# A routed feed-forward layer on one core: two graphs per pass over all weight groups, instead of three, four and one

## The chip, the cores and the metric

The kernel runs on one core of one Trainium2 chip. The metric is the time of one execution on the device in microseconds (us); less is better. The median of three runs of the kernel before is 833.08 us (832.43 to 836.71).

## The reference

Four graphs of 1024 rows. Each row of `x` (1024 wide) gets a two-layer graph attention result added; the kernel computes that result in the form its fixed-size masks allow, as rows of a list that each row of `x` picks by an index. Then comes the routed feed-forward part, which the change concerns:

```python
xn = layernorm(x)                       # [4, 1024, 1024]
logits = xn @ Wr + br
weights, idx = top_k(logits, 128)       # 128 tokens of each graph
tokens = sort(idx)
fx = xn[tokens]                         # [4, 128, 1024]
h = gelu(fx @ W1 + b1)                  # W1 [1024, 4096]
out_l = h @ W2 + b2                     # W2 [4096, 1024]
xn[tokens] += softmax(weights) * out_l
return x + xn
```

All in float32; the kernel writes each matrix operand as a high and a low part and takes three products (high-high, high-low, low-high).

## The kernel before, in words

For each graph b the attention layers come first (layer 0: PE at L951; layer 1: L1000). Its rows go to DRAM (`layer_rows`). POOL then adds them to the eight tiles of `x1` by gathers (`pool_x1`, L233), DVE takes the statistics of each tile (`dve_tile`, L245 and L247), turns them into logits (`dve_norm`, L265 to L280), counts ranks (`dve_rank`, L321) after PE has spread the logits (`pe_spread`, L300), and builds a one-hot matrix (L334) by which PE picks the 128 tokens (`pe_pick`, L342). ACT writes the base result of each tile (`act_base`, L287), SP stores it (`sp_base`, L293). POOL gathers the token rows (L473, L484, L496), ACT normalises them (L542), PE transposes them (`pe_turned`, L554), ACT and DVE make the high and the low part `fxT` (L562, L570).

The feed-forward part (`make_ffn`) runs in passes. The 4096 hidden features are eight groups of four chunks of 128 (`FG = 4`, `NGRP = 8`). A pass has an up half: for each chunk j, 24 products (L746) of a 128 x 128 weight block with the columns of the pass's graphs, 128 columns per graph; then gelu (L698), the high part (L700) and the low part (L627). And a down half: for each graph and each half of the 1024 outputs one block of 12 products of 512 columns (L728), which DVE adds to `acc` (L651 in the first pass of a graph, L654 later). Weights of each pass come from DRAM as eight pieces of 512 KB (SP: `sp_up` L440, `sp_down` L447); ACT makes the high part (w1: L672, w2: L692), DVE the low part (w1: L579, w2: L613). w1's split parts have two buffers, w2's one per chunk; a raw buffer is loaded again when its low part has been made.

The passes of before: 0 to 2 take graphs 0, 1 and 2 (384 columns), 3 to 7 all four (512 columns), 8 to 10 graph 3 alone with groups 0 to 2 again (128 columns): 11 passes. Graph 3's statistics, ranks, tokens and transposes are interleaved in passes 0 to 2, since graph 3 is ready last. The bounds and the verdict, which say whether the list form of the attention may be used, stand in passes 3 and 4 (`dve_bounds`, `dve_bound_sums`, `dve_verdict`), the softmax over the tokens' weights in pass 3. Rows are updated (L659) and scattered (L510) for graphs 0 to 2 in pass 7, for graph 3 in the last.

Order is written by hand: each engine has its own list, and `beside(e, p, at)` is called in pass p after chunk `at` (0 to 3) or after block `at - FG`. Every engine runs its list strictly in order, and so do SP's and POOL's queues. In the down half of a pass other than the first, DVE makes two low parts of the next pass's w1 before it adds the first block:

```python
            if not first and not (isinstance(p, int) and p == PASSES - 1):
                for j in range(2):
                    w1_low(e, (p + 1) * FG + j, j, False)
            for r, (b, h) in enumerate(blocks_of(p)):
                ...
                e.wait_ge(down_made, downs(p) + r + 1)
```

and PE may start block r (from 2 on) when block r - 2 has been added.

## Time and profile before

| | |
|---|---|
| median of three runs | 833.08 us (832.43 to 836.71) |
| the profiled execution | 827.65 us |
| its span, first to last instruction | 825.8 us |
| mean granted TensorE clock | 0.950 |
| PE busy | 668.0 us (81%) |
| DVE busy | 548.3 us (66%) |
| ACT busy | 336.8 us (41%) |
| POOL busy | 162.6 us (20%) |
| DMA | 143.38 MB, mean 174 GB/s |

The profile is of one execution. PE is the matrix engine, DVE, ACT and POOL the vector, scalar and general engines, SP issues most DMAs. A busy share is an average over stages. The recorded duration of a product is longer than the distance to the next one, since products are pipelined; the spacing of starts is what a stream of them costs.

### The profile page before, as it was taken

The numbers are of one execution on the slowest core, as the hardware profiler recorded it, in microseconds if no ns is written. First come the engines' busy times: TensorE is split into PE (matmuls) and PEld (weight loads), VectorE is DVE, ScalarE is ACT, GpSimd is POOL, SyncE is SP. The second block draws the span as 40 slices with busy tenths as digits, with TensorE's granted clock in tenths as the row PEclk, the third lists the DMA queues.
The fourth block names the chain that finished last, engine by engine and source line by source line (L and its number), as shares of the span: only waits on it lengthen the run. The fifth ranks groups of instructions, "written<-read, shape, count | busy, mean of one in ns | idle before, by whom it ended". The sixth has DMA issues, their size and how long they took to land.

```text
span 825.8 us, 9543 instructions
## 1 busy us (share of the span) xinstructions
PE 668.0 (81%) x3280; PEld 553.3 (67%) x3280; DVE 548.3 (66%) x1091; ACT 336.8 (41%) x566; POOL 162.6 (20%) x139
## 2 busy tenths in 40 slices
PE   0005778968997699969599697798989999999994
PEld 0004667746786578847598587686868888787994
DVE  8877797979976886787369846445452524345673
ACT  4535454554653264334344425161321505041561
POOL 0336132474605700611330000200000000001000
PEclk9999998979999899998799899899999999999998
DMA  8933077476289637989995606751331405052750
GB/s 269 313 131 115 30 243 264 166 158 162 102 288 262 151 128 282 250 234 369 372 232 198 230 1 210 274 154 52 102 102 49 135 23 175 25 158 98 229 180 29
DMA packets 94088, 143.38 MB, mean 174 GB/s; under 512 B 7634, under 2 KB 67154, under 8 KB 94036
## 3 DMA queue, kind: packets, MB, share of 16 engines
q1 hardware_dynamic: 84308, 115.44, 41.5%
q0 software_dynamic: 9728, 27.30, 14.4%
q8 instruction: 26, 0.43, 0.2%
q14 instruction: 26, 0.21, 0.1%
HBM read 115.42 MB, written 27.30 MB: 173 GB/s over the span
## 4 chain that ended last, share of the span: by engine, by line
PE 45%; DVE 27%; issue 12%; DMA 7%; ACT 4%; POOL 3%; SPq 0%; POOLq 0%; DVEq 0%; ACTq 0%
PE ps L746 17%; PE ps L728 15%; PE ps L1000 7%; DVE bn L245 3%; DVE ps L247 3%; PE ps L951 3%; DVE top_at L1039 3%; DVE top L1038 2%; DMA layer_rows<-y 2%; POOL x L233 2%; DVE diag L321 1%; DVE hT_lo L981 1%; ACT exp L964 1%; PE ps L300 1%; DMA fx<-layer_rows,token 1%
## 5 line engine op out<-in xcount | busy, mean ns | idle before, releaser
L746 PE MATMUL ps<-fxT_hi,fw_hi 128*128 128x512 f32 (+2 forms) x352 | 122.0, 347 | 3.5 <-DVE fxT_lo L570 2.5
L746 PE MATMUL ps<-fxT_hi,fw_lo 128*128 128x512 f32 (+2 forms) x352 | 121.4, 345 | 0.0
L746 PE MATMUL ps<-fxT_lo,fw_hi 128*128 128x512 f32 (+2 forms) x352 | 121.3, 345 | 0.0
L728 PE MATMUL ps<-fw_hi,hid_hi 128*128 128x512 f32 x256 | 105.1, 411 | 17.2 <-DVE fx L654 13.8
L1000 PE MATMUL ps<-w_hi,hT_hi 128*128 128x512 f32 x256 | 106.9, 417 | 0.0
L728 PE MATMUL ps<-fw_hi,hid_lo 128*128 128x512 f32 x256 | 103.6, 405 | 0.0
L728 PE MATMUL ps<-fw_lo,hid_hi 128*128 128x512 f32 x256 | 102.9, 402 | 0.0
L1000 PE MATMUL ps<-w_lo,hT_hi 128*128 128x512 f32 x256 | 102.8, 402 | 0.0
L1000 PE MATMUL ps<-w_hi,hT_lo 128*128 128x512 f32 x256 | 102.4, 400 | 0.0
L692 ACT ACTIVATE fw_hi<-fw 128x1024 fp32r<-128x1024 f32 x44 | 46.1, 1049 | 135.5 <-PE ps L728 135.5
L654 DVE TENSOR_TENSOR fx<-fx,ps 128x512 f32<-128x512 f32 x56 | 38.1, 686 | 79.5 <-PE ps L728 79.2
L579 DVE TENSOR_TENSOR fw_lo<-fw,fw_hi 128x1024 fp32r<-128x1024 f32 x44 | 52.9, 1220 | 52.9 <-ACT fw_hi L672 52.9
L233 POOL DMA_INDIRECT x<-layer_rows,index x32 | 54.5, 1704 | 101.3 <-DMA layer_rows<-y 67.4
L746 PEld LDWEIGHTS ps<-fxT_hi,fw_hi 128*128 128x128 f32 x352 | 67.0, 190 | 11.0 <-issue 1.9
L672 ACT ACTIVATE fw_hi<-fw 128x1024 fp32r<-128x1024 f32 x44 | 45.5, 1053 | 70.2 <-PE ps L746 52.6
L746 PEld LDWEIGHTS ps<-fxT_lo,fw_hi 128*128 128x128 f32 x352 | 67.0, 190 | 6.4
L728 PEld LDWEIGHTS ps<-fw_hi,hid_hi 128*128 128x128 f32 x256 | 49.4, 193 | 32.5 <-DVE fx L654 16.9
L746 PEld LDWEIGHTS ps<-fxT_hi,fw_lo 128*128 128x128 f32 x352 | 66.9, 190 | 6.4
L1010 ACT ACTIVATE y<-ps,minus 128x512 f32<-128x512 f32 x32 | 22.0, 688 | 97.5 <-PE ps L1000 97.3
L613 DVE TENSOR_TENSOR fw_lo<-fw,fw_hi 128x1024 fp32r<-128x1024 f32 x44 | 53.8, 1222 | 10.5 <-ACT fw_hi L692 9.4
L510 POOL DMA_INDIRECT out_dram<-x,token x4 | 3.9, 974 | 287.4 <-DVE x L659 287.4
L951 PE MATMUL ps<-cxT_hi,w_hi 128*128 128x256 f32 x128 | 41.8, 327 | 22.7 <-DVE cxT_lo L929 18.4
(225 smaller groups left out, 1297.6 us busy)
## 6 DMA issues: line engine op xcount, KB each, us to landing
fw<-in_L_ffn_W_dram SPq DMA_DIRECT2D x88, 512.0 KB, 4.6
xa<-in_x_dram SPq DMA_DIRECT2D x32, 512.0 KB, 4.8
x<-in_x_dram SPq DMA_DIRECT2D x8, 2048.0 KB, 11.7
out_dram<-x SPq DMA_DIRECT2D x32, 512.0 KB, 5.3
layer_rows<-y SPq DMA_DIRECT2D x16, 512.0 KB, 4.5
x<-in_L_xattn_W_dram SPq DMA_DIRECT2D x8, 512.0 KB, 7.3
cs<-in_ctx_dram SPq DMA_DIRECT2D x16, 256.0 KB, 3.6
y<-in_L_xattn_W_dram SPq DMA_DIRECT2D x2, 512.0 KB, 7.7
```

What stands on the lines that cost most here:

```text
L233: e.indirect_dma_start(out=s.x1[:, t], out_offset=None, in_=rows, element_offset=first, in_offset=bass.IndirectOffsetOnAxis(ap=index_of(b) ...
L245: s.v.inc(e.bn_stats(s.bn[:, t, h], s.x1[:, t, h * HALF:(h + 1) * HALF]))
L247: s.v.inc(e.tensor_tensor_reduce(out=s.products, in0=s.x1[:, t], in1=s.wr[:], scale=1.0, scalar=0.0, op0=ALU.mult, op1=ALU.add, accum_out= ...
L579: e.tensor_tensor(w1s[1][:, j % 2], w1[:, j], w1s[0][:, j % 2].bitcast(F32), ALU.subtract).then_inc(w1_lo, 1)
L613: e.tensor_tensor(w2s[1][:, j], w2[:, j], w2s[0][:, j].bitcast(F32), ALU.subtract).then_inc(w2_lo, 1)
L654: e.tensor_tensor(part, part, ps[:, 2 + r % 2], ALU.add).then_inc(added, 1)
L672: e.activation(w1s[0][:, j % 2], w1[:, j], ACT.Copy).then_inc(w1_hi, 1)
L692: e.activation(w2s[0][:, j], w2[:, j], ACT.Copy).then_inc(w2_hi, 1)
L728: ins = e.matmul(ps[:, 2 + r % 2], hids[w][:, j, b * P:(b + 1) * P], w2s[x][:, j, h * HALF:(h + 1) * HALF], start=(j == 0 and n == 0), sto ...
L746: ins = e.matmul(ps[:, j % 2, at], w1s[w][:, j % 2, kk], fxT[x][:, kk, at], start=(kk == 0 and i == 0), stop=(kk == KD - 1 and i == 2))
L951: ins = e.matmul(ps[:, c % 2, 0:GROUP], w0s[w][:, kk, c * P:(c + 1) * P], cxT[x][:, kk], start=(kk == 0 and i == 0), stop=(kk == KI - 1 an ...
L1000: ins = e.matmul(z, hT[w][:, u, kk, r * P:(r + 1) * P], w1s[x][:, kk, cols], start=False, stop=(kk == KD - 1 and i == 2))
```

## The change

`FIRST = 2`: passes 0 to 7 take graphs 0 and 1 over all eight weight groups, passes 8 to 15 graphs 2 and 3 over all eight again. So there are 16 passes of 256 columns, each with four down blocks. PE's first pass waits for the transposed graphs 0 and 1 only; graph 2 is summed, normalised and transposed in the down half of pass 0. Graph 3: x half 1 is loaded behind pass 1's weights; POOL gathers tiles 0 to 3 when w2's last chunk of pass 0 is there and tiles 4 to 7 when w1's last chunk of pass 1 is there; statistics in passes 1 to 3, norms in 3 and 4, ranks in 4 to 6, the pick in 6, tokens and transposes in 7. ACT's base tiles go to the ends of passes 4 and 5, SP's stores to passes 6 and 7. The softmax moves to pass 7, the bounds to 8, the verdict to 9. Passes 0 to 9 and the last are written out for every engine, 10 to 14 are a loop.

The diff, changed lines with the lines that place them:

```diff
...
-EARLY = 3
+FIRST = 2
...
-    def pool_x1(e, b):
+    def pool_x1(e, b, tiles=range(NT)):
 
...
-        for t in range(NT):
+        for t in tiles:
             if t % (NT // 2) == 0:
...
-    PASSES = NGRP + EARLY
+    PASSES = 2 * NGRP
...
     def early(p):
-        return isinstance(p, int) and p < EARLY
-
-    def late(p):
-        return isinstance(p, int) and p >= NGRP
+        return isinstance(p, int) and p < NGRP
...
     def graphs_of(p):
-        return range(0, B - 1) if early(p) else range(B - 1, B) if late(p) else range(B)
+        return range(0, FIRST) if early(p) else range(FIRST, B)
...
     def downs(p):
-        if early(p):
-            return p * (2 * (B - 1))
-        if late(p):
-            return 2 * B * NGRP - 2 * EARLY + 2 * (p - NGRP)
-        return p * (2 * B) - 2 * EARLY
+        return p * (2 * FIRST)
...
     def chunk_of(p, j):
-        return (p - NGRP if late(p) else p) * FG + j
-
-    def passes(e, turn, unrolled):
-
-        for p in range(unrolled):
+        return p * FG + j if early(p) else p * FG + (j - NF)
+
+    def passes(e, turn):
+
+        for p in range(NGRP + 2):
             turn(p)
-        with e.Fori(unrolled, NGRP - 1) as p:
+        with e.Fori(NGRP + 2, PASSES - 1) as p:
             turn(p)
-        for p in range(NGRP - 1, PASSES):
-            turn(p)
+        turn(PASSES - 1)
...
     def sp_first_down(e, js):
...
-    f.sp_first_down, f.sp_bias_down, f.w2_in = sp_first_down, sp_bias_down, w2_in
+    f.sp_first_down, f.sp_bias_down, f.w1_in, f.w2_in = sp_first_down, sp_bias_down, w1_in, w2_in
...
             if beside and isinstance(p, int):
...
-        passes(e, turn, EARLY + 1)
+        passes(e, turn)
...
     def turned_bank(q):
-        return (0, 1, 5, 6, 2, 3, 5, 6)[q]
+        return q if q < 2 else 5 + q % 2
...
     def pe_turned(e, b):
...
+        if b >= 2:
+            e.wait_ge(fx_lo, 2 * b)
...
         def turn(p):
...
-            full = isinstance(p, int) and p == EARLY
+            full = isinstance(p, int) and p == NGRP - 1
...
             for r, (b, h) in enumerate(blocks_of(p)):
-                if first and r in (3, 4):
-                    w1_low(e, FG + r - 3, r - 3, False)
+                if first and r >= 2:
+                    w1_low(e, FG + r - 2, r - 2, False)
...
-                if isinstance(p, int) and p == (EARLY if b == B - 1 else 0):
-                    if r == 0 or b == B - 1:
+                if isinstance(p, int) and p in (0, NGRP):
+                    if r == 0:
                         e.wait_ge(bias_in, 16)
-                        e.wait_ge(fx_turned, 2 * (b + 1) if b == B - 1 else 2 * (B - 1))
+                        e.wait_ge(fx_turned, 2 * FIRST if first else 2 * B)
...
-                if h and isinstance(p, int) and p == (PASSES - 1 if b == B - 1 else NGRP - 1):
+                if h and isinstance(p, int) and p in (NGRP - 1, PASSES - 1):
                     e.wait_ge(added, downs(p) + r + 1)
...
                 if beside and isinstance(p, int):
...
-        passes(e, turn, EARLY + 2)
+        passes(e, turn)
...
     def w1_high(e, p, j, first=False):
...
-                if isinstance(p, int) and p == EARLY and j == 2:
+                if isinstance(p, int) and p == NGRP - 1 and j == 2:
                     e.wait_ge(wl_soft, 1)
...
-        passes(e, turn, EARLY + 1)
+        passes(e, turn)
...
         def turn(p):
...
-            full = isinstance(p, int) and p == EARLY
+            full = isinstance(p, int) and p == NGRP - 1
...
-                if full and j == 0:
+                if isinstance(p, int) and p == NGRP and j == 0:
                     e.wait_ge(fx_lo, 2 * B)
...
-        e.wait_ge(fx_lo, 2 * (B - 1))
-        passes(e, turn, EARLY + 2)
+        e.wait_ge(fx_lo, 2 * FIRST)
+        passes(e, turn)
...
-            f.sp_first_down(e, (0, 1))
+            f.sp_first_down(e, (0,))
...
+            f.sp_first_down(e, (1,))
+            f.sp_bias_down(e)
...
-            s.sp_x(e, B - 1, halves=(1,))
-            f.sp_bias_down(e)
...
             def beside(e, p):
-                if p == EARLY - 1:
-                    for t in range(NT):
+                if p == 1:
+                    s.sp_x(e, B - 1, halves=(1,))
+                if p in (6, 7):
+                    for t in range((p - 6) * NT // 2, (p - 5) * NT // 2):
                         s.sp_base(e, B - 1, t)
             f.sp(e, beside)
...
         def gpsimd(e):
-            def x1(b):
+            def x1(b, next_weights=None):
 
...
-                s.pool_x1(e, b)
+                s.pool_x1(e, b, range(NT // 2))
+                if next_weights:
+                    e.wait_ge(next_weights, 32)
+                s.pool_x1(e, b, range(NT // 2, NT))
...
-            x1(B - 1)
+            x1(B - 1, f.w1_in[FG - 1])
...
-            f.dve_sum(e, 2)
-            f.dve_turned(e, 2)
+
+            TILES_AT = {(1, FG): 0, (1, FG + 1): 1, (1, FG + 2): 2, (2, 2): 3, (2, FG): 4, (2, FG + 1): 5,
+                        (2, FG + 2): 6, (3, 2): 7}
+            LAST_RANKS_AT = {(4, FG + 3): 0, (5, 2): 1, (5, 3): 2, (5, FG): 3, (5, FG + 1): 4, (5, FG + 2): 5,
+                             (6, 2): 6, (6, 3): 7}
...
             def beside(e, p, at):
-                if p == 0 and FG <= at < FG + 6:
-                    s.dve_tile(e, B - 1, at - FG)
-                if p == 1 and at < 2:
-                    s.dve_tile(e, B - 1, at + 6)
-                if p == 1 and 2 <= at < FG:
-                    s.dve_norm(e, B - 1, at - 2)
-                if p == 1 and at >= FG + 3:
-                    s.dve_rank(e, B - 1, at - FG - 3)
-                if p == 2 and at < FG:
-                    s.dve_rank(e, B - 1, at + 3)
-                if p == 2 and at == FG - 1:
-                    s.dve_rank(e, B - 1, NT - 1)
+                if (p, at) == (0, FG):
+                    f.dve_sum(e, 2)
+                if (p, at) == (0, FG + 3):
+                    f.dve_turned(e, 2)
+                if (p, at) in TILES_AT:
+                    s.dve_tile(e, B - 1, TILES_AT[p, at])
+                if (p, at) == (3, FG):
+                    s.dve_norm(e, B - 1, 0)
+                if (p, at) == (4, FG):
+                    s.dve_norm(e, B - 1, 1)
+                if (p, at) in LAST_RANKS_AT:
+                    s.dve_rank(e, B - 1, LAST_RANKS_AT[p, at])
+                if (p, at) == (6, FG):
                     s.dve_onehot(e, B - 1)
-                if p == 2 and at == FG + 1:
+                if (p, at) == (6, FG + 2):
                     s.dve_chosen(e, B - 1)
                     f.dve_tokens(e, B - 1)
-                if p == 2 and at == FG + 4:
+                if (p, at) == (7, 2):
                     f.dve_sum(e, B - 1)
-                if p == 2 and at == FG + 5:
+                if (p, at) == (7, FG + 2):
                     f.dve_turned(e, B - 1)
-                if p == EARLY and at == 3:
+                if (p, at) == (8, 3):
                     dve_bounds(e)
-                if p == EARLY and at == FG + 1:
+                if (p, at) == (8, FG + 1):
                     dve_bound_sums(e)
-                if p == EARLY + 1 and at == FG:
+                if (p, at) == (9, FG):
                     dve_verdict(e)
             f.dve(e, beside)
...
-            f.act_tokens(e, 2)
-            f.act_turned(e, 2)
...
             def beside(e, p, at):
-                if p == 1 and at == FG:
-                    for t in range(NT // 2):
+                if (p, at) == (0, FG):
+                    f.act_tokens(e, 2)
+                    f.act_turned(e, 2)
+                if p in (4, 5) and at == FG:
+                    for t in range((p - 4) * NT // 2, (p - 3) * NT // 2):
                         s.act_base(e, B - 1, t)
-                if p == 2 and at < FG:
-                    s.act_base(e, B - 1, NT // 2 + at)
-                if p == 2 and at == FG:
+                if (p, at) == (7, FG):
                     f.act_tokens(e, B - 1)
                     f.act_turned(e, B - 1)
             f.act(e, beside)
...
-            for b in range(B - 1):
+            for b in range(2):
                 f.pe_turned(e, b)
...
             def beside(e, p, at):
-                if p == 1 and at == FG + 2:
+                if (p, at) == (0, FG + 2):
+                    f.pe_turned(e, 2)
+                if (p, at) == (4, FG + 2):
                     s.pe_spread(e, B - 1)
-                if p == 2 and at == FG + 1:
+                if (p, at) == (6, FG + 1):
                     s.pe_pick(e, B - 1)
-                if p == 2 and at == FG + 5:
+                if (p, at) == (7, FG + 1):
                     f.pe_turned(e, B - 1)
-                if p == EARLY and at == FG:
+                if (p, at) == (8, FG):
                     pe_bounds_turn(e)
-                if p == EARLY + 1 and at == 0:
+                if (p, at) == (9, 0):
                     pe_bounds_spread(e)
```

## Rows read from the trace of the kernel before

**Rows 1.** The chain of waits in order of time: start us, us, what ran
```profile
405.41 18.45 PE ps L746 x96
...
487.72 16.67 PE ps L746 x96
504.39 0.02 issue
...
518.37 10.04 PE ps L728 x36
...
534.35 11.17 PE ps L746 x48
...
699.18 22.63 PE ps L728 x96
721.81 21.79 PE ps L746 x96
```

**Rows 2.** Busy time by stretch: stretch and us, engines (instructions), PEclk, DMA share, GB/s
```profile
405.41:487.72 82.31, 74.65 (x341) 64.46 (x342) 58.33 (x118) 29.83 (x37) 12.90 (x8) 0.94 0.69 195
504.39:534.35 29.96, 21.46 (x97) 16.89 (x96) 14.01 (x24) 7.62 (x9) 5.67 (x6) 0.89 0.81 284
556.69:583.30 26.61, 23.36 (x100) 18.30 (x101) 12.27 (x38) 3.22 (x4) 0.00 (x0) 1.00 0.13 40
605.63:632.94 27.31, 24.15 (x97) 18.91 (x96) 12.30 (x42) 3.22 (x4) 0.00 (x0) 0.94 0.11 35
632.94:760.50 127.56, 127.56 (x553) 103.42 (x553) 54.85 (x61) 38.97 (x48) 1.97 (x2) 1.00 0.35 107
782.40:792.90 10.50, 10.50 (x97) 10.50 (x95) 8.14 (x10) 7.83 (x12) 0.00 (x0) 1.00 0.72 221
781.80:798.00 16.20, 16.20 (x121) 15.16 (x120) 11.88 (x14) 10.41 (x16) 0.00 (x0) 1.00 0.80 258
```

**Rows 3.** Instructions in order of time, PE then DVE, ahead of the first pass
```profile
391.15 2.16 PE L554 MATMUL ps<-ident,fx 128*128 128x128 f32 x16
402.04 1.97 PE L554 MATMUL ps<-ident,fx 128*128 128x128 f32 x8 [8.72 <-ACT fx L542]
...
392.72 2.47 DVE L570 TENSOR_TENSOR fxT_lo<-ps,fxT_hi 128x512 fp32r<-128x512 f32 x4
```

**Rows 4.** The same view of PE in layer 0: first and last of 12 products
```profile
135.85 0.28 PE L951 MATMUL ps<-cxT_hi,w_hi 128*128 128x256 f32 x1
...
137.16 0.28 PE L951 MATMUL ps<-cxT_hi,w_lo 128*128 128x256 f32 x1
```

**Rows 5.** Groups by line and shape from 480 us: busy, mean ns, idle before
```profile
L613 DVE TENSOR_TENSOR fw_lo<-fw,fw_hi 128x1024 fp32r<-128x1024 f32 x36 | 44.1, 1225 | 9.1 <-ACT fw_hi L692 8.1
...
L692 ACT ACTIVATE fw_hi<-fw 128x1024 fp32r<-128x1024 f32 x36 | 37.7, 1048 | 130.3 <-PE ps L728 130.3
...
L698 ACT ACTIVATE hid<-ps,fb 128x512 f32<-128x512 f32 x20 | 13.6, 678 | 24.0 <-PE ps L746 24.0
...
L698 ACT ACTIVATE hid<-ps,fb 128x128 f32<-128x128 f32 x12 | 4.3, 358 | 3.1 <-PE ps L746 3.1
```

**Rows 6.** Instructions in order of time: SP's issue, POOL's first and last gather, ACT
```profile
399.97 0.40 SPq L440 DMA_DIRECT2D fw<-in_L_ffn_W_dram  x1
...
404.89 1.57 POOL L233 DMA_INDIRECT x<-layer_rows,index  x1 [13.77 <-DMA fw<-in_L_ffn_W_dram]
...
418.91 1.54 POOL L233 DMA_INDIRECT x<-layer_rows,index  x1 [0.30 <-issue]
...
433.01 1.06 ACT L672 ACTIVATE fw_hi<-fw 128x1024 fp32r<-128x1024 f32 x1 [7.97 <-DMA fw<-in_L_ffn_W_dram]
```

**Rows 7.** DMA queues (packets, MB, share) and issues (median us to landing)
```profile
q0 software_dynamic: 9728, 27.30, 14.4%
...
x<-layer_rows,index POOLq DMA_INDIRECT x32, 11.8
```

**Rows 8.** The chain of waits: one tile's statistics, one norm chain's two ends
```profile
428.79 1.20 DVE bn L245 x2
429.99 1.13 DVE ps L247
...
460.22 0.09 DVE values L265
...
464.19 0.06 DVE shift L280
```

**Rows 9.** Instructions in order of time: the last row update
```profile
815.77 1.28 DVE L659 SCALAR_TENSOR_TENSOR x<-fx,weight,x 128x1024 f32<-128x1024 f32 x1
```

## The prediction

> **What bounds the kernel now.** I read the page first, then the windows of the feed-forward part, then the chain of waits, then the queues of SP, POOL and ACT around its start. The change leaves everything ahead of the feed-forward passes as it is, so the sum begins at their first product, 405.41 us, and ends at the last row update (L659), 815.77 us [rows 1, 9]: 410.4 us, nearly half of the span. In that stretch TensorE decides. Where nothing disturbs it, it runs without a gap: the stretch 632.94 to 760.50 is 127.56 us busy out of 127.56 [rows 2].
>
> The stream alone costs, by spacing and not by the recorded length of a product (which is pipelined): 96 up products of 512 columns take 21.79 us, 96 of 384 columns 16.67 us, and 96 down products of 512 columns 22.63 us [rows 1]; up products of 128 columns come every 10.50 / 97 = 0.108 us [rows 2]. Before, the up half is 3 x 16.67 + 5 x 21.79 + 288 x 0.108 = 190.1 us, and the down half, 768 products, 8 x 22.63 = 181.0. Together 371.1 us. So 410.4 - 371.1 = 39.3 us are waits, low clock, and graph 3's own small products. Three places hold nearly all of it [rows 1, 2]: passes 0 and 1 take 82.3 us for 2 x (16.67 + 16.97) = 67.3 of stream (15.0 over); pass 2's down half, until graph 3 is ready, takes 29.96 for 16.97 (13.0 over); and the down halves of the passes with the bounds and the verdict take 26.61 and 27.31 for 22.63 (4.0 and 4.7 over).
>
> **The start.** PE has graphs 0 and 1 transposed by 393.3 us and DVE their low parts by 395.2; then PE idles 8.72 us for graph 2's gathered tokens [rows 3]. The new kernel waits for `fx_lo` of two graphs only: first product at 395.3, **10.1 us earlier**. The high part of chunk 0 and 1 of the up weights is already there, as before.
>
> **The stream.** Now 16 passes of 256 columns. Twelve products of 256 columns in layer 0 run from 135.85 to 137.16 us, 1.31 us for 11 steps, 0.119 us each [rows 4]. 16 x 96 x 0.119 = 182.8 us, against 190.1: **7.3 us less**, because the 128-column products of the late passes (0.108 for half the columns) go away. The down half has the same 768 products. Stream after: 363.8 us.
>
> Here a rule of the Trainium skill speaks against the change. In rows 4 a 256-column product starts every 0.119 us, although each brings a new weight load. "TensorE: Matmul & The Clock Gate", under "Measured speedup vs the span model", says that a weight load overlaps running products only when the row group differs, which is not so here. By that rule each load (128 columns / 1.2 = 107 ns by that page, an estimate) would stand bare, and the sum would end above 870 us; by the row it does not.
>
> **The weights.** Sixteen passes instead of eleven load 4.2 MB each and split it: 40 more conversions on ACT at 1.05 us and 40 on DVE at 1.22 [rows 5]. I cost these at nothing in steady passes. Cover: a pass lasts 11.4 + 11.3 = 22.7 us. ACT has 8 x 1.05 plus four pairs of gelu and copy; a gelu lies between 0.36 and 0.68, some 0.47 [rows 5], so 12 to 13 us. The tightest link is: up product group 0 ends, ACT makes the high part (1.05), DVE the low part (1.22), some 2.5 us with the hops, while group 1 runs 24 x 0.119 = 2.86 us. The late passes of before do that in 24 x 0.108 = 2.6 us with PE busy 16.20 of 16.20 us [rows 2], so it fits. For DMA, the same row shows 4.2 MB in 16.2 us at a share of 0.80: 13 of 22.7 us. If the cover is gone, each group adds what the link lacks; that is the slow rival.
>
> **Passes 0 and 1 (where I expect the new waits).** The queues, SP's order now being one w2 chunk, the last layer row, one w2 chunk, the bias, two w2 chunks, `att`, pass 1's weights, and only then x half 1. Before, w1 of pass 1 was issued at 399.97 and ACT waited for it until 433.01 [rows 6]: it stood behind x half 1 and beside the eight gathers that POOL issued from 404.89 to 420. A gather lands after 11.8 us and the software queue takes 14.4% of the span [rows 7]; its 27.3 MB in 119 us is 2.3 us for 512 KB. In the new order w2's last chunk lands at about 406 (POOL saw it at 404.89 [rows 6], and the bias, 512 KB, now stands ahead of it), then tiles 0 to 3 are gathered beside pass 1's first weights (4 x 2.3 = 9.2 us). If the small pieces of w1 progress only as gathers drain, as at 433, w1's first chunk lands near 418. It is needed at 411, ahead of graph 2's scaling on ACT, and PE stands at `pe_turned(2)` behind that: up to 5 us. Ends: 0 and 12; I take 5. Low clock at the start, seen as 18.45 for 16.67 us [rows 1], costs 1.8, the first gelu and w2 chunk 1.2, and clock after the wait 1.2. At pass 1's end DVE needs w1 of pass 2 before it adds any block; that load stands behind x half 1, which lands near 435 (from 406: 13 us for pass 1's weights, 9.2 for four gathers, 6.5 for 2 MB), and beside gathers 4 to 7, so it lands at 440 to 449; DVE must have it some 7 us after the up half ends at 438 to be in time. Ends 0 and 12; I take 7 and 1.5 for the clock after it. Sum 17.7 us, against 15.0 before.
>
> **Graph 3 on DVE.** A tile's statistics take 1.20 + 1.13 and change, 2.4 us [rows 8]; one fits between two block adds (PE works 2.8 us per block, and is one block ahead). Passes 1 and 2: 1 us. A norm chain takes from 460.22 to 464.19, 4.0 us [rows 8], placed after the first add of passes 3 and 4: PE waits about 2 in pass 3; in pass 4 the spread product itself covers it, 0.5. Ranks in pass 5: 0.6. Pass 6: pick waits for the one-hot, 1.9. Pass 7: the softmax steps sit now between groups of 2.86 us with two table loads on ACT, then the token scaling and transposes: 4, ends 1 and 8. Sum 10.0 us against 13.0 before. ACT's 8 base tiles go to the ends of passes 4 and 5, where ACT has 8 us free, and SP's stores behind passes 6 and 7's loads: the stall from 504.39 to 518.37 [rows 1], which was made of them, has no successor in my sum. POOL's token rows and the softmax of graph 3 wait on the same events as before, one pass or more ahead of use.
>
> **Bounds and verdict.** Same instructions, at passes 8 and 9, where again four blocks follow: 3.5 and 4.5 us (4.0 and 4.7 before).
>
> **Work moved in.** Graph 3's spread, pick, transposes and the small products, 5.7 us, stay inside; graph 2's 8 transposes come in. They took 1.97 us at low clock [rows 3], ends 0.7 and 2; I take 1.1. End effects (last product to L659), 1.4.
>
> **Sum.** After: 395.3 + 363.8 + 17.7 + 10.0 + 8.0 + 6.8 + 1.4 = 803.0, against 815.77: 12.8 us less (10.1 by the start and 7.3 by the stream, less 4.6 us more of waits and small work: 43.9 for 39.3). The profiled execution took 827.65 us around its span of 825.8, and the median of the runs is 833.08, 5.4 above it; I take the difference off the median: **820.3 us**. A measurement of this kernel can tell about 0.5% (4.2 us) from no change.
>
> **Rivals.**
> (a) The queues clear in time: w1 of passes 1 and 2 is issued early and is not starved, so both DMA waits and their clock losses (14.7 us) vanish. For it: the new order puts pass 1's weights ahead of x half 1 and splits the gathers. Against it: 433.01. 833.1 - 12.8 - 14.7 = 805.6. Chance 0.25.
> (b) The waits of graph 3 grow: a starved load in passes 1 and 2 at its upper ends (12 + 12 instead of 5 + 7) gives 833.1 - 12.8 + 12 = 832.3, no change. For it, DVE's fixed order puts every block add behind a weight that may be late. Chance 0.14.
> (c) Slower: the weight link. In the up half, groups 2 and 3 of each pass wait for DVE's low part, because w2's subtraction (1.22) stands ahead of it in DVE's queue. It decides from 0.8 us per pass (12.8 / 16); at a bare subtraction late in both groups, 16 x 2 x 0.9 = 29 us, it gives 849. Against it: the last passes of before keep up at a shorter group. Chance 0.08.
> (d) Weight loads not hidden: 1536 - 1056 = 480 more at 0.108 us (the pace of the 128-column products [rows 2]) is 52 us more, and the 7.3 are lost: about 880. Rows 4 speak plainly against it. This is the rule of the Trainium skill named above. Chance 0.01.
> (e) The change doesn't do what it says: first product still late because w2's chunk or the `b1` transpose gates it, 8 of the 10 us lost: 828. Chance 0.07.
> The forecast itself, 812 to 827, has 0.45.
>
> **Chances and range.** Faster by over 0.5% (under 828.9) takes the forecast, (a), 0.05 of (e) and 0.04 of (b): 0.79; within 0.5%, the other 0.02 of (e) and 0.10 of (b): 0.12; slower, (c) and (d): 0.09. The range 803 to 831 leaves out (c), (d) and the edges of (a) and (b).
>
> **What would show it.** First product of L746's successor near 395; 96 up products in 11.4 us and 96 down in 22.6 in passes 10 to 14, with PE busy all of the stretch at full clock; PE waiting once late in pass 0 (for the transposed graph 2) and once late in pass 1 (behind DVE and w1's landing); no 14 us gap near the base stores; L659 of the last graph near 802. I am wrong if a steady pass takes more than 23.5 us, if the first product comes after 400, or if waits outside passes 0 and 1 exceed 25 us.

## The result, and the profile after

The changed kernel takes **802.18 us** (median of 4 runs, 800.11 to 805.17) against 834.85 (4 runs), a ratio of 0.9613 with a 95% interval of 0.9569 to 0.9657. With more runs (r_same below) it is 802.08 against 832.93, 0.9628 (0.9603 to 0.9653): 31 us or 3.7% less. The prediction had the sign, but 820.3 and a range that begins at 803.0; the gain is 2.4 times the 12.8 us forecast.

The busy time by stretch, one row for each up and each down half (stretch and us, then PE, PEld, DVE, ACT and POOL busy with their instructions, granted clock, DMA share, GB/s):

```profile
395.30:410.36 15.06, 12.24 (x97) 11.87 (x98) 8.84 (x11) 9.53 (x13) 3.97 (x2) 1.00 1.03 380
410.36:422.44 12.08, 12.08 (x58) 9.85 (x58) 5.95 (x8) 5.12 (x7) 3.20 (x3) 1.00 1.08 247
422.44:433.97 11.53, 11.53 (x97) 11.53 (x97) 9.78 (x12) 8.49 (x12) 0.39 (x1) 1.00 1.05 374
433.97:445.90 11.93, 11.51 (x49) 8.72 (x49) 9.72 (x17) 2.90 (x4) 7.69 (x4) 1.00 1.09 291
...
481.60:495.01 13.41, 11.69 (x51) 8.86 (x50) 10.37 (x31) 2.79 (x4) 0.00 (x0) 1.00 0.50 158
...
506.50:520.01 13.51, 13.19 (x55) 9.71 (x54) 8.51 (x27) 7.33 (x8) 0.00 (x0) 1.00 0.47 156
...
531.53:542.96 11.43, 11.43 (x50) 8.94 (x50) 10.41 (x15) 7.33 (x8) 0.00 (x0) 1.00 1.01 364
542.96:554.50 11.54, 11.54 (x97) 11.54 (x97) 9.00 (x12) 8.49 (x12) 0.00 (x0) 1.00 0.62 186
554.50:571.95 17.45, 16.34 (x66) 13.15 (x65) 8.47 (x15) 2.79 (x4) 1.14 (x2) 0.80 0.68 241
...
608.90:623.42 14.52, 11.92 (x52) 9.05 (x51) 9.37 (x34) 2.79 (x4) 0.00 (x0) 1.00 0.49 165
...
635.40:651.05 15.65, 12.84 (x49) 9.98 (x49) 9.58 (x39) 2.79 (x4) 0.00 (x0) 0.90 0.40 132
651.05:788.00 136.95, 136.34 (x864) 122.89 (x863) 81.91 (x96) 65.75 (x94) 0.96 (x1) 1.00 0.48 154
```

Read the pass lengths from it. A pass is 11.5 us of up half and 11.2 to 11.4 of down half when nothing disturbs it; passes 10 to 15 are the last row, PE busy 136.34 of 136.95 us. Pass 0's down half (12.08, with graph 2's transposes of 0.87 inside) and all of pass 1 (11.53 + 11.93) are nearly undisturbed, where the first two passes of before are 15.0 us over their stream [rows 2]. Most of what is left lies in the down halves of pass 3 (a norm), pass 4 (the other norm and the spread), pass 6 (17.45: the pick, and a clock of 0.80), pass 8 (bounds) and pass 9 (verdict); pass 0's up half is 2.8 us over, and passes 2 and 7 are 1.5 and 2.7 us over.

The chain of waits has the stream's pace (start us, us, what):

```profile
651.05 11.65 PE ps L740 x96
662.70 11.20 PE ps L722 x48
673.89 11.50 PE ps L740 x96
```

These answer to [rows 1]: 96 up products of 256 columns in 11.50 us are 0.120 us each, 48 down products in 11.20 are 0.233. Each product brings a load of its own (863 loads beside 864 products in the last row above), and the loads do not add to the 0.120 us. The Trainium skill ("TensorE: Matmul & The Clock Gate", "The mechanism") says that a weight load overlaps running products only when the row group differs; this trace does not agree, for these loads fill the whole array. The same section also says that a load is pulled ahead when it targets the background weight buffer, and with that the trace agrees. The prediction used the first sentence alone, under the heading that follows it.

The instructions in order of time around pass 0, PE, then SP, POOL and ACT:

```profile
396.06 0.39 PE L740 MATMUL ps<-fxT_hi,fw_hi 128*128 128x256 f32 x1 [1.81 <-DVE fxT_lo L564]
...
398.71 0.40 SPq L432 DMA_DIRECT2D fw<-in_L_ffn_W_dram  x1
...
402.90 0.38 SPq L432 DMA_DIRECT2D fw<-in_L_ffn_W_dram  x1
...
406.08 2.53 POOL L233 DMA_INDIRECT x<-layer_rows,index  x1 [14.36 <-DMA fw<-in_L_ffn_W_dram]
...
433.58 2.07 POOL L233 DMA_INDIRECT x<-layer_rows,index  x1 [19.41 <-DMA x<-in_x_dram]
...
411.22 1.99 ACT L666 ACTIVATE fw_hi<-fw 128x1024 fp32r<-128x1024 f32 x2
416.45 1.25 ACT L534 ACTIVATE fx<-fx,token_fx,chosen 128x1024 f32<-128x1024 f32 x1 [3.24 <-DVE fx L524]
...
434.82 1.05 ACT L666 ACTIVATE fw_hi<-fw 128x1024 fp32r<-128x1024 f32 x1
437.02 1.06 ACT L666 ACTIVATE fw_hi<-fw 128x1024 fp32r<-128x1024 f32 x1 [1.15 <-DMA fw<-in_L_ffn_W_dram]
```

The first product comes at 396.06. Pass 1's first two w1 chunks are issued at 398.71 and 402.90, the first gather only at 406.08, and ACT converts both chunks at 411.22 with no wait for DMA ahead of it: there is no successor to the 7.97 us at 433.01 of [rows 6]. At pass 1's end x half 1 has landed (POOL goes on at 433.58), pass 2's first w1 chunk is converted at 434.82 without a wait for DMA, and the second at 437.02 after 1.15 us of waiting.

From the first product to the last row update's start (788.15) it is 392.1 us, against 410.4 in the execution shown of before. The stream is 16 x (11.5 + 11.2) = 363.4 of it, so waits, low clock and small products are 28.7 us, where the prediction had 43.9. By place they are 4.4 us in passes 0 and 1 (15.0 before), 15.3 in passes 2 to 7 (13.0 before, in pass 2's down half), 8.3 in the passes with the bounds and the verdict (8.7 before), and 0.7 elsewhere (2.6 before).

### The profile page after: what moved, and what is told of

It reads as the page before. It is cut to its first block, busy times and chain, and to the rows that moved or that the text cites. A ratio compares the mean times of both kernels' runs of the same rounds, so it can differ in the third digit from the quotient of the medians.

```text
span 798.2 us, 10980 instructions
## 1 busy us (share of the span) xinstructions
PE 657.4 (82%) x3760; PEld 562.8 (71%) x3760; DVE 594.0 (74%) x1151; ACT 383.6 (48%) x646; POOL 164.5 (21%) x139
## 4 chain that ended last, share of the span: by engine, by line
PE 45%; DVE 28%; DMA 9%; issue 8%; ACT 5%; POOL 3%; SPq 0%; POOLq 0%; ACTq 0%; DVEq 0%
PE ps L740 18%; PE ps L722 16%; PE ps L994 6%; DVE top_at L1033 3%; DMA fw<-in_L_ffn_W_dram 3%; DVE top L1032 3%; PE ps L945 3%; DVE bn L245 2%; DVE ps L247 2%; DMA layer_rows<-y 2%; POOL x L233 2%; DVE hT_lo L975 1%; DVE diag L321 1%; DVE y L1012 1%; PE ps L300 1%
## 5 line engine op out<-in xcount | busy, mean ns | idle before, releaser
L740 PE MATMUL ps<-fxT_hi,fw_hi 128*128 128x256 f32 x512 | 145.7, 285 | 4.5 <-DVE fxT_lo L564 1.8
L740 PE MATMUL ps<-fxT_lo,fw_hi 128*128 128x256 f32 x512 | 145.1, 283 | 0.0
L740 PE MATMUL ps<-fxT_hi,fw_lo 128*128 128x256 f32 x512 | 144.9, 283 | 0.0
L686 ACT ACTIVATE fw_hi<-fw 128x1024 fp32r<-128x1024 f32 x64 | 67.1, 1048 | 130.6 <-PE ps L722 125.9
L740 PEld LDWEIGHTS ps<-fxT_hi,fw_hi 128*128 128x128 f32 x512 | 98.1, 192 | 5.9 <-DVE fw_lo L573 3.2
L740 PEld LDWEIGHTS ps<-fxT_lo,fw_hi 128*128 128x128 f32 x512 | 98.1, 192 | 0.7
L740 PEld LDWEIGHTS ps<-fxT_hi,fw_lo 128*128 128x128 f32 x512 | 98.0, 192 | 0.0
L573 DVE TENSOR_TENSOR fw_lo<-fw,fw_hi 128x1024 fp32r<-128x1024 f32 x64 | 77.0, 1222 | 27.0 <-ACT fw_hi L666 26.4
L607 DVE TENSOR_TENSOR fw_lo<-fw,fw_hi 128x1024 fp32r<-128x1024 f32 x64 | 78.3, 1223 | 19.1 <-ACT fw_hi L686 19.1
L666 ACT ACTIVATE fw_hi<-fw 128x1024 fp32r<-128x1024 f32 x64 | 65.9, 1052 | 30.8 <-PE ps L740 27.8
L964 DVE SCALAR_TENSOR_TENSOR exp<-exp,relu 128x256 f32<-128x256 f32 x64 | 26.4, 423 | 46.6 <-ACT exp L958 46.6
## 6 DMA issues: line engine op xcount, KB each, us to landing
x<-in_x_dram SPq DMA_DIRECT2D x8, 2048.0 KB, 11.2
```

Source lines behind the costliest of these rows:

```text
L573: e.tensor_tensor(w1s[1][:, j % 2], w1[:, j], w1s[0][:, j % 2].bitcast(F32), ALU.subtract).then_inc(w1_lo, 1)
L607: e.tensor_tensor(w2s[1][:, j], w2[:, j], w2s[0][:, j].bitcast(F32), ALU.subtract).then_inc(w2_lo, 1)
L666: e.activation(w1s[0][:, j % 2], w1[:, j], ACT.Copy).then_inc(w1_hi, 1)
L686: e.activation(w2s[0][:, j], w2[:, j], ACT.Copy).then_inc(w2_hi, 1)
L740: ins = e.matmul(ps[:, j % 2, at], w1s[w][:, j % 2, kk], fxT[x][:, kk, at], start=(kk == 0 and i == 0), stop=(kk == KD - 1 and i == 2))
L964: e.scalar_tensor_tensor(out=exp0[:, c % 4], in0=exp0[:, c % 4], scalar=1.0, in1=relu0[:, c % 2], op0=ALU.min, op1=ALU.add).then_inc(h_sum, 1)
```

## The experiments

Times are medians beside runs of the kernel before on the same chip. There the kernel before took 832.93 us (chip of r_same to r_xfirst_8), 833.03 (r_base_early to r_all) and 832.73 (b_hold), so medians of different chips are compared as they stand. "Stretch" is the time from the first up product to the start of the last row update in the profiled execution; it leaves out what happens ahead of the passes.

| run | median us | ratio to before (95%) | first product | stretch |
|---|---|---|---|---|
| before, as shown | 833 | 1 | 405.4 | 410.4 |
| b_look, before again | 835.08 (one run) | | 411.2 | 411.9 |
| changed, as shown | 802.18 | 0.9613 (0.9569 to 0.9657) | 396.1 | 392.1 |
| r_same | 802.08 | 0.9628 (0.9603 to 0.9653) | 400.9 | 390.3 |
| r_gate3 | 809.45 | 0.9721 (0.9696 to 0.9746) | 408.0 | 388.8 |
| r_xfirst | 812.48 | 0.9759 (0.9733 to 0.9786) | 397.2 | 402.4 |
| r_xfirst_8 | 822.96 | 0.9853 (0.9817 to 0.9888) | 399.7 | 412.1 |
| b_hold | 833.63 | 1.0003 (0.9976 to 1.0030) | 410.4 | 413.2 |
| r_base_early | 814.30 | 0.9767 (0.9721 to 0.9813) | 400.5 | 402.5 |
| b_base_late | 826.66 | 0.9916 (0.9881 to 0.9952) | 409.7 | 404.1 |
| r_bounds | 797.90 | 0.9584 (0.9538 to 0.9631) | 398.9 | 386.6 |
| r_all | 791.00 | 0.9494 (0.9457 to 0.9530) | 398.4 | 380.6 |

The runs test two theories of the wait at 433 before the change. Theory G: the gathers in flight hold back w1's small pieces. Theory Q: w1 was late because it stood behind x half 1 in SP's queue.

**r_same.** No edit, five rounds.

> The changed kernel again, with more rounds. If the measured gain is the kernel's own, its median stands 3.4 to 4.3% below the kernel before again and its profiled span 27 to 33 us below; if part of it came from one lucky set of runs, the gain is nearer to the 1.6% that the prediction gave, or to the 27.6 us between the two spans shown.

31 us again, so the gain is no luck. The span missed its expectation: 801.3 us is 24.5 below the 825.8 shown, not 27 to 33; below the span of b_look (833.2) it is 31.9. Its trace has the first product at 400.9 and the stretch at 390.3: what differs between executions lies mostly ahead of the passes.

**r_gate3.** The early start alone undone.

```diff
-        e.wait_ge(fx_lo, 2 * FIRST)
+        e.wait_ge(fx_lo, 2 * (B - 1))
...
-                if (p, at) == (0, FG):
-                    f.dve_sum(e, 2)
-                if (p, at) == (0, FG + 3):
-                    f.dve_turned(e, 2)
+            f.dve_sum(e, 2)
+            f.dve_turned(e, 2)
```

(the last two ahead of `beside`, the same move on ACT and PE, and DVE's first add waits for the transposes of three graphs.)

> The early start alone undone: graph 2 is summed, scaled and transposed ahead of the passes, so the first product waits for three graphs. Theory 1 (PE's stream decides, so each us of start counts): first product near 406 instead of 396, pass 0's transposes (0.9 us) gone from the inside, and 8 to 10 us slower than the changed kernel. Rival (the early start is eaten by waits for weights in pass 0): under 4 us slower.

7.4 us slower than r_same, just under what theory 1 gave and well over its rival. Instructions in order of time on PE:

```profile
404.67 1.97 PE L548 MATMUL ps<-ident,fx 128*128 128x128 f32 x8 [5.68 <-ACT fx L534]
408.05 0.58 PE L740 MATMUL ps<-fxT_hi,fw_hi 128*128 128x256 f32 x1 [0.85 <-DVE fxT_lo L564]
```

The first product waits for graph 2's scaling again and comes at 408.0. The stretch is 1.5 to 3.3 us shorter than the changed kernel's, so about that much of the early start is given back inside. Busy time by stretch says where, pass 0 and then passes 1 and 2, first r_same, then r_gate3:

```profile
400.90:427.04 26.14, 24.29 (x154) 21.68 (x155) 14.07 (x16) 14.66 (x20) 7.25 (x4) 1.00 1.05 324
427.04:474.80 47.76, 46.51 (x290) 40.78 (x290) 42.34 (x63) 22.56 (x32) 8.11 (x4) 1.00 0.98 301
...
408.05:434.65 26.60, 26.01 (x146) 23.52 (x147) 13.12 (x15) 11.85 (x17) 6.18 (x4) 0.89 1.01 280
434.65:480.40 45.75, 45.75 (x291) 40.88 (x290) 41.03 (x61) 22.54 (x32) 7.36 (x4) 1.00 0.92 266
```

Pass 0 is no shorter in r_gate3: it saves the transposes but starts at a lower granted clock after PE's wait. Passes 1 and 2 take 2.0 us less: after the later start PE waits less there.

**r_xfirst and r_xfirst_8.** x half 1 back ahead of pass 1's weights; in the second also POOL's gathers in one go.

```diff
             f.sp_first_down(e, (2, 3))
+            s.sp_x(e, B - 1, halves=(1,))
...
-                if p == 1:
-                    s.sp_x(e, B - 1, halves=(1,))
...
-            x1(B - 1, f.w1_in[FG - 1])
+            x1(B - 1)
```

(the last two lines in r_xfirst_8 alone.)

> SP loads x half 1 ahead of pass 1's weights, as before the change; POOL's gathers are held as in the changed kernel. Theory G (w1's small pieces were starved by eight gathers in flight): w1 of pass 1 lands some 6 us later (2 MB), by 417, and the kernel is 0 to 4 us slower than the changed one. Theory Q (what counts is the place behind x half 1 in SP's queue): w1 lands at 425 or later and the kernel is 8 us or more slower.

> As r_xfirst, and POOL issues its eight gathers in one go, as before the change. Theory G: w1 of pass 1 lands at 430 or later, as at 433 before the change, PE stands in pass 0's down half, and the kernel is 8 to 14 us slower than the changed one. Theory Q: no later than in r_xfirst, within 2 us of it.

Instructions in order of time, r_xfirst, ACT and then PE:

```profile
415.50 1.06 ACT L666 ACTIVATE fw_hi<-fw 128x1024 fp32r<-128x1024 f32 x1 [2.01 <-DMA fw<-in_L_ffn_W_dram]
428.59 1.06 ACT L666 ACTIVATE fw_hi<-fw 128x1024 fp32r<-128x1024 f32 x1 [12.04 <-DMA fw<-in_L_ffn_W_dram]
...
430.83 1.97 PE L548 MATMUL ps<-ident,fx 128*128 128x128 f32 x8 [9.91 <-ACT fx L534]
```

and r_xfirst_8:

```profile
430.92 1.06 ACT L666 ACTIVATE fw_hi<-fw 128x1024 fp32r<-128x1024 f32 x1 [14.47 <-DMA fw<-in_L_ffn_W_dram]
440.76 1.06 ACT L666 ACTIVATE fw_hi<-fw 128x1024 fp32r<-128x1024 f32 x1 [8.79 <-DMA fw<-in_L_ffn_W_dram]
...
443.00 1.97 PE L548 MATMUL ps<-ident,fx 128*128 128x128 f32 x8 [19.12 <-ACT fx L534]
```

10.4 and 20.9 us slower than r_same. Theory G is right about the first w1 chunk (by 417 in the one, at 430 or later in the other), and Theory Q as stated falls with the 10.5 us between the two medians, where it allowed 2. But both of G's prices are too low (0 to 4 and 8 to 14 us), and the 10.4 of r_xfirst is what Q had named. G had only the first chunk in view: the second, issued at 411.02 in r_xfirst, behind x half 1 and after the first gather (409.29), is converted at 428.59, and ACT's list has both chunks ahead of graph 2's scaling, for which PE stands 9.91 us. In r_xfirst_8 PE stands 19.12 us there. The place in SP's queue matters, then, since it decides whether a chunk travels before the gathers or beside them. The two traces are not a clean measure of the first chunk alone: in r_xfirst_8 it was issued 5.7 us ahead of the first gather and in r_xfirst 7.4, and when its fifth gather was issued (419.23) it had already travelled 13.9 us, longer than in r_xfirst altogether. b_hold below is the cleaner test. In the new kernel, **the order that the change gives to SP's and POOL's queues is worth 10 to 21 us**; with both undone the gain is down to 10 us.

**b_hold.** The kernel before, with the gathers held back.

```diff
             e.wait_ge(f.w2_in[FG - 1], 16)
+            e.wait_ge(f.w1_in[0], 32)
             x1(B - 1)
```

> The kernel before, with graph 3's gathers held until w1's first chunk of pass 1 has landed; SP's order is the old one, x half 1 ahead. Theory G (the gathers starve w1): that chunk lands by 416 instead of 433, 12 to 16 us after its issue, and the gathers start then, 10 us later. Theory Q (place behind x half 1): it lands after 425 all the same. The time is no test, since the tiles' statistics come later: within 8 us of the kernel before either way.

Instructions in order of time, POOL and then SP and ACT, and at the end ACT in b_look, the kernel before without the edit:

```profile
418.06 2.35 POOL L233 DMA_INDIRECT x<-layer_rows,index  x1 [21.33 <-DMA fw<-in_L_ffn_W_dram]
...
405.01 0.40 SPq L440 DMA_DIRECT2D fw<-in_L_ffn_W_dram  x1
...
430.11 1.99 ACT L672 ACTIVATE fw_hi<-fw 128x1024 fp32r<-128x1024 f32 x2
...
438.88 1.06 ACT L672 ACTIVATE fw_hi<-fw 128x1024 fp32r<-128x1024 f32 x1 [7.34 <-DMA fw<-in_L_ffn_W_dram]
```

POOL goes on at 418.06, when the chunk issued at 405.01 has landed: 13 us after its issue and not 33 [rows 6], with x half 1 still ahead of it. That is the 12 to 16 us of Theory G, 2 us later in the trace than it named, since this execution started its passes 5 us late. In b_look the same chunk is issued at 405.56 and converted at 438.88, again 33 us. The time does not move (ratio 1.0003), and the rows of pass 0, from its first up product to that of pass 1, show why, b_look and then b_hold:

```profile
411.20:448.33 37.13, 36.05 (x169) 32.36 (x170) 23.13 (x35) 13.09 (x17) 12.92 (x8) 0.93 1.06 281
...
410.40:446.99 36.59, 35.55 (x169) 31.86 (x169) 23.18 (x35) 12.79 (x17) 13.91 (x8) 0.95 0.97 234
```

With w1 there in time pass 0 is 0.5 us shorter. So the late w1 kept ACT waiting in the kernel before but cost PE next to nothing: once both chunks were converted ACT had to wait for PE anyway (6.01 us in b_look, until 448.58), while in the changed kernel graph 2's scaling stands behind them and PE waits for it. The 10 to 21 us above are what the old order would cost the new kernel, not what it cost the old one.

**b_look.** The kernel before once more.

> The kernel before, one more profiled execution. If the shown one (first product 405.4, last row update 815.8, 410.4 us between) is typical, both marks come within 2 us; if its start was early by chance, the first product comes at 407 to 410 and the stretch between stays at 410 to 413.

The second case, a little beyond its bounds at the start: the first product comes at 411.2, not 407 to 410, and the stretch is 411.9 us. In b_hold and b_base_late, where that part is the same code, it comes at 410.4 and 409.7. The execution that the prediction read started its passes some 5 us earlier than these three, about what its time was below the median (5.4 us). What made it early is not shown.

**r_base_early and b_base_late.** Graph 3's base rows in the old manner in the new kernel, and in the new manner in the old one.

```diff
-                if p in (6, 7):
-                    for t in range((p - 6) * NT // 2, (p - 5) * NT // 2):
+                if p == 5:
+                    for t in range(NT):
                         s.sp_base(e, B - 1, t)
...
-                if p in (4, 5) and at == FG:
-                    for t in range((p - 4) * NT // 2, (p - 3) * NT // 2):
+                if p == 4 and at == FG:
+                    for t in range(NT // 2):
                         s.act_base(e, B - 1, t)
+                if p == 5 and at < FG:
+                    s.act_base(e, B - 1, NT // 2 + at)
```

> The changed kernel with graph 3's base rows in the old manner: ACT's tiles 4 to 7 inside pass 5's up half, all eight stores behind pass 5's loads in SP's queue. Theory (a store that waits for a tile holds the weight loads behind it, as before the change from 504 to 518 us): SP stands until pass 5's up half is nearly over, pass 6's first w1 chunks land late, DVE's first add waits for them, and the kernel is 5 to 12 us slower than the changed one. Rival (passes of two graphs have enough room): under 2 us slower.

> The kernel before, with only the base rows moved: ACT's tiles to the ends of passes 2 and 3, SP's stores to the ends of its passes 3 and 4. If the stores alone made the 14 us gap, pass 2's down half shrinks and the kernel gains 6 to 10 us on the kernel before; if the gap is then filled by the wait for graph 3's tokens, which stood behind it, it gains under 4.

r_base_early is 12.2 us slower than r_same. Its chain of waits shows how a store holds the weights:

```profile
539.72 1.24 ACT x L287
...
540.98 0.33 SPq L293
...
541.41 0.39 SPq L432
...
542.95 5.93 DMA fw<-in_L_ffn_W_dram
...
548.90 1.06 ACT fw_hi L666
...
551.13 0.69 DVE fx L648
...
551.86 7.56 PE ps L722 x24
```

ACT makes the last base tile at 539.72, SP stores it and only then issues w1 of pass 6, whose second chunk lands at 548.9; DVE adds the first block at 551.13, and PE, which waited 8.4 us, comes back at low clock (24 products in 7.56 us instead of 5.6, granted 0.75). b_base_late gains 6.4 us on the kernel before, the lower end of its first case. In its chain of waits pass 2's up half ends at 509.39 and pass 3 begins at 532.48:

```profile
492.73 16.66 PE ps L746 x96
...
517.86 8.68 PE ps L728 x36
...
532.48 11.14 PE ps L746 x48
```

The down half takes 23.1 us (509.39 to 532.48) where it took 29.96 [rows 2]: 6.9 us of the 13.0 over its stream were the stores, and 6.1 stay, part of them the end of the half, from 526.54, in which DVE sums, ACT scales and PE transposes graph 3's tokens. In the changed kernel those tokens have other products over them.

**r_bounds and r_all.** The same work in better places.

```diff
-                if (p, at) == (8, 3):
+                if (p, at) == (8, FG + 2):
                     dve_bounds(e)
-                if (p, at) == (8, FG + 1):
+                if (p, at) == (9, 1):
                     dve_bound_sums(e)
-                if (p, at) == (9, FG):
+                if (p, at) == (9, FG + 2):
                     dve_verdict(e)
...
-                if (p, at) == (8, FG):
+                if (p, at) == (9, 0):
                     pe_bounds_turn(e)
-                if (p, at) == (9, 0):
+                if (p, at) == (9, 3):
                     pe_bounds_spread(e)
```

r_all adds:

```diff
-                if (p, at) == (3, FG):
+                if (p, at) == (3, FG + 2):
                     s.dve_norm(e, B - 1, 0)
-                             (6, 2): 6, (6, 3): 7}
+                             (5, FG + 3): 6, (6, 1): 7}
-                if (p, at) == (6, FG):
+                if (p, at) == (6, 2):
                     s.dve_onehot(e, B - 1)
-                if (p, at) == (6, FG + 2):
+                if (p, at) == (6, FG):
                     s.dve_chosen(e, B - 1)
...
-                if (p, at) == (6, FG + 1):
+                if (p, at) == (6, FG):
                     s.pe_pick(e, B - 1)
```

> The changed kernel with the bounds after the third block of pass 8, the verdict after the third block of pass 9. Each took 3.4 and 4.9 us of PE's time between the first and the third block. If their place is what costs, pass 8 loses under 0.5 us and pass 9 about 1, and the kernel gains 5 to 7 us on the changed one; if their DVE time costs wherever it stands, under 2.

> As r_bounds, and the first norm after the third block of pass 3, the last ranks at the end of pass 5 and in pass 6's second chunk, the one-hot in pass 6's third chunk, and the pick after the first block. Passes 3 and 6 lost 2.2 and 6.3 us beyond their stream, 2.4 of it the pick itself. Expected: 3 to 5 us less than r_bounds, 9 to 12 less than the changed kernel, 790 to 793 us; if the low clock after the pick comes from the pick's own products and not from the wait ahead of it, only 2 to 3 less than r_bounds.

r_bounds is at 797.9, 4.2 us under r_same, between its two cases. Its chain of waits shows the place to be what costs:

```profile
601.47 11.52 PE ps L740 x96
612.98 11.20 PE ps L722 x48
624.19 2.87 PE ps L740 x24
...
660.07 11.20 PE ps L722 x48
```

Pass 8 lasts 22.7 us, so the bounds cost nothing there; from pass 8's start to pass 10's down half it is 58.6 us against 65.35 before this edit (597.35 to 662.70), 6.75 less. Pass 9 still has 1.7 us over its stream, where about 1 was expected. The whole gained 4.2 us, less than the two passes; executions of one kernel lie over 4 us apart, so nothing more can be read from that. r_all is at **791.0 us** (787.6 to 793.2), 5.1% under the kernel before and 11 under the changed one, as expected; under r_bounds it is 6.9, more than the 3 to 5 expected. Busy time by stretch:

```profile
474.17:497.11 22.94, 22.94 (x147) 20.46 (x146) 19.73 (x39) 11.28 (x16) 0.00 (x0) 1.00 0.57 184
545.05:569.53 24.48, 24.48 (x162) 22.30 (x162) 17.46 (x26) 11.27 (x16) 1.92 (x2) 1.00 0.80 267
```

Pass 3 takes 22.94 us for 24.92 and pass 6 24.48 for 28.99, PE busy throughout at full clock.

## Why the prediction was wrong, by its own steps

- **The step that failed: passes 0 and 1.** The prediction took 5 and 7 us for waits on starved weights, with their clock losses 14.7 us of the 17.7, and the profile shows 3.5 us over the stream in all of passes 0 and 1 (26.4 + 23.5 for 45.4, less 0.9 for the transposes). PE did not wait late in pass 0 or late in pass 1, as it was to, and the last row update came at 788.15 and not near 802. That gathers in flight hold back a load is real (b_hold), but it was put in the wrong place. Pass 1's first chunk was taken to travel beside the gathers, when in the new order it is issued 7 us ahead of the first one, with no x half 1 ahead of it. Pass 2's first chunk was taken to land at 440 to 449: x half 1 landed as forecast (433.58 for 435), but the chunk was there by 434.82, before gathers 4 to 7 could hold it. The rate assumed ahead of the gathers was the steady one of [rows 2], 4.2 MB in 13 us or 323 GB/s, while DMA moved 421 there (the rows at the end). The case against rival (a) was the wait at 433.01, read as a cost; by b_hold its removal is worth 0.5 us of PE's time in the kernel before. Rival (a), 805.6 us at a chance of 0.25, is what came; the measured time is 3.4 us below it. The low clock at the start, 1.8 us of the 17.7, did not come either: pass 0 is granted 1.00.
- **The reference point.** The forecast took the difference of one execution off the median. That execution's passes began at 405.4, those of three others with the same first part at 409.7 to 411.2. In the changed kernel and its variants with the early start they began at 396.1 to 400.9. So the start is worth 10 us as forecast, but the stretch had to be compared by itself: 410.4 and 411.9 before, 392.1 and 390.3 after, where 17.4 - 10.1 - 4.6 = 2.7 less was forecast. In the two executions shown it is 18.3 less; 15.2 of the missing 15.6 are waits and small work (43.9 against 28.7), nearly all of it the first point.
- **The start** was right: 396.06 for 395.3. Undoing it costs 7.4 us and not 10; passes 1 and 2 give some 2 back.
- **The stream** was right: 363.4 for 363.8 us.
- **The weights' cover** was right: passes of 22.7 us, PE busy 136.34 of 136.95, so rival (c), the weight link, and (d), bare weight loads, are out. So is (e), a late first product.
- **Graph 3 and the work moved in**, passes 2 to 7: 15.3 us over the stream against 10.0 + 5.7. The sum is right, its parts less so: pass 6 alone is 6.3, of which 2.8 is low clock, pass 7 less than the 4 given.
- **Bounds and verdict**: 3.4 and 4.9 for 3.5 and 4.5.
- **The base stores** having no successor was right, and r_base_early shows their new place worth 12 us in the new kernel. But the 14 us gap before was not all made of them: moving them took 6.9 us out of that down half (b_base_late).

What the 31 us are made of: some 10 are the start and some 20 the stretch (18.3 and 21.6 in two pairs of executions). Of the stretch, 7.7 are the stream (371.1 to 363.4), the rest fewer waits; the kernel before could have had 6.4 us from the stores' place alone (b_base_late). r_xfirst_8 and r_base_early price what the old queue order (10 to 21) and the old place of the stores (12) would cost the new kernel; they are no shares of the 31.

## What to carry to other kernels

Ask of every transfer both what stands ahead of it in its queue and what will be in flight beside it: here a 512 KB load behind the same 2 MB took 13 us or 33 us by whether gathers were beside it. Then ask what waits for it: the 33 us cost the kernel before nothing that could be measured, and a like delay cost the new one 10 us or more, since its scaling stood behind the load in ACT's list. A long wait in one engine's list is no price until it is undone. Put stores that wait for a late tile behind loads by a whole pass, and put long chains of small vector operations after the block whose result nobody waits for: moves of that kind (bounds, verdict, a norm, with the last ranks, the one-hot and the pick placed earlier) took the changed kernel from 802 to 791 us. Take a forecast's difference from a stretch that the change touches, and look at a second execution before trusting where it starts.

## What the runs showed of the hardware

- DMA was as busy with gathers in flight as without, but moved about half as much. In the changed kernel, before the first gather (406.08) and after the fourth was issued (412.63), engine POOL, granted clock, DMA share and GB/s:

```profile
400.00:404.00 4.00, 0.00 (x0) 1.00 1.03 421
...
416.00:420.00 4.00, 0.00 (x0) 1.00 1.08 224
```

  The load that suffered is w1's, and w2's was not measured by itself.
- PE's granted clock fell once in pass 6: after 1.11 us of waiting and the pick's 16 small products, the products of 512 columns came 0.43 us apart from 563.99 to 569.11, the 1.2 GHz level, and then 0.23 apart again; that stretch is granted 0.80. In r_all the same pick without the wait left the clock at 1.00, but r_xfirst and r_bounds, with a wait of 1.1 us, took only 5.71 and 5.70 us for the 24 products after the pick, where r_same, r_gate3, r_xfirst_8 and r_base_early, with the same wait, took 7.24 or 7.25. What decides between these stays open.
